# Two fused cross-attention layers: keys and queries stacked by way of DRAM, all context products made in one early pass

## What was changed

Keys and queries are no longer copied between partitions of SBUF. Each pair of split parts is written to DRAM in one DMA and read back into the stack, by 3 DMAs for keys and 6 for queries; the parity masks of the queries go, since `q_stack` is zeroed once and only the 16 rows of each parity are written. The context is split once, for both layers: `K(layer, pair)` and `V(layer, pair)` are all made in the prologue and in jobs 0 and 1, the values stay in `v_ctx`, and the keys wait in DRAM. The prologue fills no `k_stack` rows on GpSimd. Weight loads have another order, and from the sixth on all splits of layer 0 are made by GpSimd. In jobs 0 to 5 the row for the MLP is turned (`TY`) after the first scores of the next job, not at the end of its own. The value stationary has 17 columns a head instead of 32.

```diff
+LOADS = [WK0, WQ0, WV0, WK1, WV1, WO0, 4, 5, 6, 7, 8, 9, 10, 11, WQ1, WO1, 16, 17, 18, 19, 20, 21, 22, 23]
+SPLIT_ON_DVE = 5
...
+    key_dram = nc.dram_tensor("key_dram", (JOBS + PAIRS, P, 2, C * T), F32)
+    query_dram = nc.dram_tensor("query_dram", (2, P, 2, C * T), F32)
...
@@ SyncE
-            def stack_rows(stack, parts, done):
-                for r, part in enumerate(parts):
-                    for p in range(4):
-                        sp.dma_start(stack[32 * r:32 * r + 32, p].bitcast(F32), part[32 * p:32 * p + 32].bitcast(F32)).then_inc(done, 16)
+            def put_keys(*name):
+                n = key_number[name]
+                wait_drained(sp, *name)
+                src = k_parts[:, n % 2].rearrange("p h c n -> p h (c n)")
+                sp.dma_start(key_dram_of(name), src.bitcast(F32)).then_inc(keys_out[n % 2], 16)
...
+            def stack_keys(slot, name, done):
+                wait_keys_out(sp, key_number[name])
+                for r, part in enumerate((0, 0, 1)):
+                    src = key_dram_of(name)[:, part, :].rearrange("(p d) n -> d p n", d=32)
+                    dst = k_stack[32 * r:32 * r + 32, slot].rearrange("d p c n -> d p (c n)")
+                    sp.dma_start(dst.bitcast(F32), src).then_inc(done, 16)
...
             def stack_queries(j):
-                sp.wait_ge(o_full, 2 * j)
-                sp.wait_ge(q_split, 4 * (j + 1))
-                stack_rows(q_stack, (q_hi, q_lo, q_hi), q_stacked)
+                sp.wait_ge(queries_out, 16 * (j + 1))
                 if j > 0:
+                    sp.wait_ge(o_full, 2 * j)
                 else:
+                    sp.wait_ge(zeros_set, 2)
+                for r, part in enumerate((0, 1, 0)):
+                    for e in range(2):
+                        src = query_dram[j % 2, :, part, :].rearrange("(p e d) n -> e d p n", e=2, d=HD)[e]
+                        first = 32 * r + HD * e
+                        dst = q_stack[first:first + HD, e].rearrange("d p c n -> d p (c n)")
+                        sp.dma_start(dst.bitcast(F32), src).then_inc(q_stacked, 16)
...
@@ TensorE
             turn_inputs(0)
+            context_keys(0, 0)
             queries(0)
-            keys(0, 0)
-            values(0, 0)
+            context_values(0, 0)
+            context_keys(0, 1)
+            context_values(0, 1)
+            context_keys(1, 0)
+            context_values(1, 0)
             turn_inputs(1)
+            context_keys(1, 1)
+            context_values(1, 1)
             for j in range(JOBS):
...
+                if late_hidden(j - 1):
+                    turn_hidden(j - 1)
                 if more:
                     queries(j + 1)
+                if j == 0:
+                    context_keys(0, 2)
...
                 scores(j, 1, 0)
-                if more:
-                    keys(j + 1, 0)
                 scores(j, 1, 1)
+                if j == 0:
+                    context_values(0, 2)
+                    context_keys(1, 2)
+                if j == 1:
+                    context_keys(1, 3)
+                    context_values(1, 3)
                 if two:
-                    keys(j + 1, 1)
+                    latent_keys(j + 1)
+                if j > 1 and layer(j) == 0:
+                    mlp_down(j - 2, 2)
                 attend(j, 0)
                 attend(j, 1)
...
-                if two:
-                    values(j + 1, 0)
...
-                turn_hidden(j)
+                if not late_hidden(j):
+                    turn_hidden(j)
...
@@ VectorE: the queries' low part
-                for e in range(2):
-                    nc.vector.tensor_scalar(q_hi[:, e], q_raw[:], vec[:, V_PARITY + e:V_PARITY + e + 1], None, ALU.mult).then_inc(q_split, 1)
...
-                    nc.vector.scalar_tensor_tensor(q_lo[:, e], q_raw[:], vec[:, V_PARITY + e:V_PARITY + e + 1],
-                                                   q_hi[:, e].bitcast(F32), ALU.mult, ALU.subtract).then_inc(q_split, 1)
+                for c in range(C):
+                    ins = nc.vector.scalar_tensor_tensor(q_parts[:, 1, c, :], bank[:, c * T:c * T + T], col(layer(j), V_QB, c),
+                                                         q_parts[:, 0, c, :].bitcast(F32), ALU.add, ALU.subtract)
@@ GpSimd
-            nc.gpsimd.memset(k_stack[MASK_ROW:MASK_ROW + 2].bitcast(F32), 1.0).then_inc(ones_set, 1)
...
                 residual_base(j)
+                if j == 0:
+                    weights_lo(SPLIT_ON_DVE, 8)
...
                 hidden_rstd(j)
+                if j == 0:
+                    weights_lo(8, L0_LOADS)
                 if j + 2 < JOBS:
                     input_lo(j + 2)
-                    context_lo(j + 2)
```

More of the change, by code:

```diff
@@ L31 @@
 LAG = 3
[L35 to L38, removed]
+WQ0, WK0, WV0, WO0, WQ1, WK1, WV1, WO1 = 0, 1, 2, 3, 12, 13, 14, 15
+FC, PROJ = ((4, 6, 8, 10), (16, 17, 18, 19)), ((5, 7, 9, 11), (20, 21, 22, 23))
+LOADS = [WK0, WQ0, WV0, WK1, WV1, WO0, 4, 5, 6, 7, 8, 9, 10, 11, WQ1, WO1, 16, 17, 18, 19, 20, 21, 22, 23]
+SPLIT_ON_DVE = 5
+L0_LOADS, FIRST_L1_MLP, LAST_PROJ = 14, 16, 22
+SLOT = {WQ0: 0, WK0: 1, WV0: 2, WO0: 3, WK1: 4, WV1: 5, WQ1: 1, WO1: 2}
+for _ell in range(2):
+    for _i in range(SLICES):
+        SLOT[FC[_ell][_i]], SLOT[PROJ[_ell][_i]] = 6 + _i, 10 + _i
+SLOTS = 14
 V_INW, V_INB, V_QB, V_KB, V_VB, V_NW, V_NB, V_FCB = 0, 2, 4, 6, 8, 10, 12, 14
@@ L53, in sources, with keys_made @@
     return 1 + layer(j)
-def k_bursts_before(j):
-    return sum(sources(i) for i in range(j))
 def latents_before(j):
     return sum(layer(i) for i in range(j))
+def keys_made(n):
+    return C * n
 def ctx_slot(j):
@@ L79, in max_turn, with late_hidden @@
     return 2 * sources(j)
+def late_hidden(j):
+    return 0 <= j < JOBS - 2
 def burst_order():
-    order = [("TI", 0), ("Q", 0), ("K", 0, 0), ("V", 0, 0), ("TI", 1)]
+    order = [("TI", 0), ("K", 0, 0), ("Q", 0), ("V", 0, 0), ("K", 0, 1), ("V", 0, 1), ("K", 1, 0), ("V", 1, 0),
+             ("TI", 1), ("K", 1, 1), ("V", 1, 1)]
     for j in range(JOBS):
@@ L90, in burst_order @@
         order += score_bursts(j, 0)
+        order += [("TY", j - 1)] if late_hidden(j - 1) else []
         order += [("Q", j + 1)] if more else []
+        order += [("K", 0, 2)] if j == 0 else []
         order += [("H1", j - 1, 0)] if early else []
@@ L94, in burst_order @@
         order += score_bursts(j, 1, 0)
-        order += [("K", j + 1, 0)] if more else []
         order += [("H1", j - 1, 1)] if early else []
         order += score_bursts(j, 1, 1)
-        order += [("K", j + 1, 1)] if two else []
+        order += [("V", 0, 2), ("K", 1, 2)] if j == 0 else []
+        order += [("K", 1, 3), ("V", 1, 3)] if j == 1 else []
+        order += [("KL", j + 1)] if two else []
         order += shifted[0][:half] + [("TM", j, 1)] + shifted[0][half:] + shifted[1]
         order += [("TO", j, 0)]
+        order += [("V", 1, 2)] if j == 0 else []
         order += [("H1", j - 1, 0)] if j > 0 and not early else []
         order += [("TO", j, 1)]
+        order += [("K", 0, 3)] if j == 0 else []
         order += [("H1", j - 1, 1)] if j > 0 and not early else []
-        order += [("V", j + 1, 0)] if two else []
         order += [("TOT", j)]
+        order += [("V", 0, 3)] if j == 0 else []
         order += [("H1", j - 1, 2)] if j > 0 else []
@@ L109, in burst_order, with key_order @@
         order += [("TI", j + 2)] if j + 2 < JOBS else []
-        order += [("V", j + 1, sources(j + 1) - 1)] if more else []
-        order += [("TY", j)]
+        order += [("VL", j + 1)] if two else []
+        order += [("TY", j)] if not late_hidden(j) else []
     order += [("H1", JOBS - 1, i) for i in range(SLICES)]
     return order
+def key_order():
+    return [name for name in burst_order() if name[0] in ("K", "KL")]
 def xattn_kernel(nc, x, ctxT, weights, vectors, rows, ident, mask1, mask2, out):
     number = {name: n for n, name in enumerate(burst_order())}
+    key_number = {name: n for n, name in enumerate(key_order())}
+    load_number = {chunk: n for n, chunk in enumerate(LOADS)}
     exp_number = {}
@@ L140, in xattn_kernel @@
         in_lo = sb("in_lo", [P, C, T], F32R)
[L141 to L146, removed]
+        q_parts = sb("q_parts", [P, 2, C, T], F32R)
+        k_parts = sb("k_parts", [P, 2, 2, C, T], F32R)
+        q_stack = sb("q_stack", [P, 2, 4, C, T], F32R)
         k_stack = sb("k_stack", [P, 3, 4, C, T], F32R)
-        v_ones = sb("v_ones", [P, 2, 2, H, 32])
+        v_ctx = sb("v_ctx", [P, JOBS, 2, H, HD + 1])
+        v_lat = sb("v_lat", [P, 2, H, HD + 1])
         probs = sb("probs", [P, PT_RING, 4 * P])
@@ L290, in stack_context @@
             def stack_context(j):
-                slot = ctx_slot(j)
                 if j > 1:
                     sp.wait_ge(o_full, 2 * (j - 1))
-                wait_drained(sp, "K", j, 0)
+                slot, done = ctx_slot(j), ctx_stacked[j % 2]
+                stack_keys(slot, ("K", layer(j), j % PAIRS), done)
```

(133 more changed lines are left out.)

382 lines of the change are left out of this document (194 added, 188 removed).

## The program it belongs to

```python
# x (8,128,256), ctx (8,128,256), 16 heads of 16
# layer 0
y = layer_norm(x) * ln1_w + ln1_b
q, k, v = y @ q_w + q_b, ctx @ k_w + k_b, ctx @ v_w + v_b
h = softmax(q k^T / 4, masked) v @ cproj_w + cproj_b + x
x = h + gelu((layer_norm(h) * ln2_w + ln2_b) @ fc_w + fc_b) @ proj_w + proj_b
# layer 1: x are the latents
q, kv = x @ q_w + q_b, concat([ctx, x]) @ kv_w + kv_b
a = softmax(q k^T / 16, masked) v @ out_w + out_b + x
out = gelu((rmsnorm(a) * postnorm_w) @ w1 + b1) @ w2 + b2 + x
```

## Baseline

| | before |
|---|---|
| median of 3 runs | 334.02 us |
| profiled execution: its time / its span | 334.6 / 332.6 us |
| TensorE matmul busy | 281.6 us (85%) |
| VectorE busy | 225.2 us (68%) |
| ScalarE busy | 186.3 us (56%) |
| GpSimd busy | 111.5 us (34%) |
| DMA, mean over the span | 32.33 MB, 97 GB/s |
| mean granted TensorE clock | 0.959 |
| chain of waits, by engine | PE 54%, DVE 18%, issue 8%, ACT 8%, SPq 6%, DMA 4%, POOL 2% |

### Its profile

How to read it: one execution, slowest core, us unless ns; L and a number is a source line. 1 busy time by engine, 2 the same in 40 slices (tenths; PEclk the granted TensorE clock), 3 DMA queues, 4 the chain that set the end, 5 groups by cost and what they waited for, 6 DMA issues and landing times.

```text
span 332.6 us, 7002 instructions
## 1 busy us (share of the span) xinstructions
PE 281.6 (85%) x2640; PEld 250.8 (75%) x2640; DVE 225.2 (68%) x425; ACT 186.3 (56%) x355; POOL 111.5 (34%) x135
## 2 busy tenths in 40 slices
PE   0170973698989999999999999999999999999695
PEld 0070941695889889989986998769987799768584
DVE  4989596748647947765894459995798159734632
ACT  3049372436657856773857638786557733683231
POOL 6703020215025624640442404596442402310200
PEclk9997696759999999999999999999999999999999
DMA  6265126612473359258212651238203381000000
GB/s 208 80 212 142 52 61 187 137 32 51 98 168 133 82 117 259 75 125 218 57 36 63 170 118 34 65 99 230 56 1 94 75 218 33 3 33 2 2 32 32
DMA packets 18432, 32.33 MB, mean 97 GB/s; under 512 B 4824, under 2 KB 7520, under 8 KB 18400
## 3 DMA queue, kind: packets, MB, share of 16 engines
q1 hardware_dynamic: 16672, 29.14, 33.6%
q0 software_dynamic: 1728, 2.76, 3.2%
HBM read 10.19 MB, written 1.05 MB: 34 GB/s over the span
## 4 chain that ended last, share of the span: by engine, by line
PE 54%; DVE 18%; issue 8%; ACT 8%; SPq 6%; DMA 4%; POOL 2%; ACTq 0%; DVEq 0%; POOLq 0%
PE bank L379 22%; PE mlp_bank L379 10%; PE o_bank L503 7%; PE bank L469 6%; DVE neg_max L927 5%; PE bank L489 5%; SPq L288 4%; PE bank L416 3%; DVE x_norm L877 3%; ACT probs L731 2%; DVE w_lo L851 1%; PE bank L528 1%; DVE k_lo L913 1%; DMA q_stack<-q_hi 1%; DMA ident_sb<-ident 1%
## 5 line engine op out<-in xcount | busy, mean ns | idle before, releaser
L927 DVE TENSOR_REDUCE neg_max<-bank 128x2 f32<-128x512 f32 (+1 forms) x96 | 60.4, 683 | 16.4 <-PE bank L469 15.8
L751 ACT ACTIVATE gelu_raw<-bank,vec 128x256 f32<-128x256 f32 x64 | 27.0, 473 | 56.4 <-PE bank L379 55.9
L469 PE MATMUL bank<-k_stack,q_stack 97*128 97x128 f32 (+1 forms) x256 | 39.0, 300 | 9.4 <-DMA k_stack<-mask_bias 7.8
L469 PEld LDWEIGHTS bank<-k_stack,q_stack 97*128 97x128 f32 x256 | 35.2, 209 | 10.6 <-DVE q_stack L1024 8.0
L379 PE MATMUL mlp_bank<-w_hi,hid_hi 128*128 128x256 f32 x128 | 37.6, 294 | 3.1 <-DVE hid_lo L995 3.1
L489 PE MATMUL bank<-q_stack,k_stack 98*128 98x256 f32 x192 | 37.4, 307 | 1.8 <-DVE k_lo L913 1.0
L379 PE MATMUL bank<-y_hi,w_hi 128*128 128x256 f32 x128 | 37.4, 292 | 1.4 <-DVE y_lo L891 1.4
L731 ACT ACTIVATE probs<-bank 128x512 f32<-128x512 f32 x64 | 34.6, 613 | 6.1 <-PE bank L489 5.7
L503 PE MATMUL o_bank<-probs,v_ones 128*32 128x128 f32 x768 | 34.9, 282 | 2.8 <-ACT probs L731 2.0
L379 PE MATMUL bank<-y_hi,w_lo 128*128 128x256 f32 x128 | 36.2, 282 | 0.0
L379 PE MATMUL bank<-y_lo,w_hi 128*128 128x256 f32 x128 | 36.2, 282 | 0.0
(11 more groups left out here) (115 smaller groups left out, 723.9 us busy)
## 6 DMA issues: line engine op xcount, KB each, us to landing
q_stack<-q_hi SPq DMA_DIRECT2D x56, 128.0 KB, 3.3
w_raw<-weights SPq DMA_DIRECT2D x24, 256.0 KB, 3.9
k_stack<-k_hi SPq DMA_DIRECT2D x72, 64.0 KB, 2.3
q_stack<-q_lo SPq DMA_DIRECT2D x28, 128.0 KB, 3.5
ctx_raw<-ctxT SPq DMA_DIRECT2D x8, 256.0 KB, 2.8
k_stack<-k_lo SPq DMA_DIRECT2D x32, 64.0 KB
x_sb<-x SPq DMA_DIRECT2D x4, 256.0 KB, 3.0
k_stack<-k_hi POOLq DMA_DIRECT2D x16, 64.0 KB, 2.5
```

What stands on the lines that cost most here:

```text
L469: mm = pe.matmul(bank[:, at:at + n * P], q_stack[rows_, p, e, c, cols], k_stack[rows_, slots, p, c, cols], start=True, stop=True)
L751: nc.scalar.activation(gelu_raw[:, i % 2, f, :], bank[:, f * T:f * T + T], ACT.Gelu_apprx_tanh, bias=col(layer(j), V_FCB, 2 * i + f)).then ...
L927: nc.vector.tensor_reduce(neg_max[:, b, first:first + 2 * heads - 1:2], bank[:].rearrange("p (h n) -> p h n", h=heads), AX.X, ALU.max, neg ...
```

## Measured

Run time went up by 6.9%.

The changed kernel took 358.65 us (median of 4 runs, 354.04 to 359.95) against 333.91 us. The ratio is 1.069, with a 95% interval of 1.049 to 1.090: slower. TensorE is busy for 297.1 us with as many instructions as before (281.6 us), at a mean granted clock of 0.908 (0.959). VectorE fell from 225.2 to 184.3 us.

A forecast was written before the change was run, and what follows sets the result against it. The prediction took TensorE to bound most of the kernel, but not its opening. Its terms, 12 (jobs 2 to 6) + 3.5 (prologue) + 3 (job 0) + 2 (job 1), about 20 us, took 334.0 to 314 us, between 304 and 323.

The forecast's parts named there:

- That TensorE work which moves out of jobs 2 to 6 is worth its full price: Jobs 2 to 6: ten context products, 14.4 us of TensorE work, move into the opening; 12 us of gain counted.
- That the late turn takes ScalarE's hidden split and table load off the score phase: Score phase of layer 1: turning the MLP's row later takes both off it, VectorE's maxima stay; within the 12 us.
- That the split of the queries on VectorE falls to a third and lies mostly off the path: VectorE: the query split, 26.2 us in q_lo alone, falls to about a third, mostly off the path; not in the sum.
- Prologue, 3.5 us expected: Prologue: x_norm saves about 6 us, DRAM adds a landing; first scores near 29 us instead of 32.77, 3.5 us gained.
- The landing: Prologue: the way through DRAM adds one landing of 2 to 3 us, and six context products fill the wait.
- Job 0, 3 us of gain expected: Job 0: four more products (5.8 us) fill idle slices and weight splits leave VectorE; 3 us net gain.
- Job 1, 2 us of gain expected: Job 1: scores of job 2 waited for q_stack pieces issued singly by SyncE; six instead of twelve issues give 2 us.
- The forecast's way to the other side: Opening, jobs 0 and 1: queued DRAM trips and GpSimd's late splits give back 12 us or more, about 330; slower 0.04.
- the 12 us of jobs 2 to 6: Jobs 2 to 6: the gain counted for context products moved out, 14.4 us of work, and the late turn.

## Looking back

### Why the prediction was wrong

The forecast was 314 us, 20 us faster; measured was a ratio of 1.069, 23 us slower. **The main cause is that the PSUM bank which holds the next job's queries comes free later, and TensorE, which goes round six banks in a fixed order, stops at it in five of the eight jobs.** Two parts of the change do that. The MLP's row is turned behind the first scores, just ahead of the queries, so ScalarE, which splits this row and loads its table (1.28 us) before it reads the queries, comes to them 8.1 us behind the first scores instead of 6.2 (job 5); and VectorE now reads that bank after ScalarE, where ScalarE alone used to empty it. In the profile TensorE waits 11.8 us for it, up to 3.4 us at once, and runs at half clock behind the longest waits.

Of the 6.9% lost, turning the row at the end of its job again gave back 2.3 points. With that done, putting the weight splits back on VectorE gave 0.8, and with both done, letting ScalarE alone drain the queries' bank gave 2.7, down to a ratio of 1.011. The late turn alone, put into the old kernel, cost 2.0 points (1.0 to 3.1). In this order the two parts that hold the bank account for 5.0 of the 6.9 points. With the weight splits undone first (351.15 us), turning the row back gave only 1.0 (347.40 us), so the bank's share is 3.7 to 5.0 points, that of the weight splits 0.8 to 2.1, and 1.1 are left.

Point by point, by the length of the stages in the two traces:

- **That TensorE work which moves out of jobs 2 to 6 is worth its full price: wrong, and the step that failed.** The forecast read a busy share of nine tenths and more as the bound. Ten products of 12 matmuls (14.4 us) left these jobs, of which I counted 12 us; the jobs became 11.1 us longer. With ten useless products put back into the kernel that had the late turn and GpSimd's splits undone, the time rose by 3.8 us (up to 9 within the intervals), not 14.4. With the queries' bank mended as well, jobs 2 to 6 took 172.3 us against 177.7 in the old kernel: the moved products bought 5.4 us, at most. At least in part TensorE had been busy because the products stood where it would else have waited. The values' product is one: without it TensorE waits 0.93 us in each of jobs 4 to 6 ahead of the last turn of the heads' outputs, and with a useless product in its place it didn't. This step explains the gain that did not come; the loss in its place is that of the next two.
- **That the late turn takes ScalarE's hidden split and table load off the score phase: the sign was wrong.** They stood ahead of the queries' read in the old kernel too, since ScalarE came to them only in the next job; the late turn has them start later. In the score phase of job 5 the split starts 4.0 us behind the first scores (224.02 against 220.05 us); in the old kernel it started 2.0 us behind them (201.31 against 199.30).
- **That the split of the queries on VectorE falls to a third and lies mostly off the path, priced at nothing: right in busy time, wrong in what it left out.** The old low part took 26.2 us in all, the new one 7.0 us, and VectorE went from 225.2 to 184.3 us busy. No run shows a gain from that: the old form had been slow but had held no bank. The new form reads PSUM and frees the bank: 0.9 us of work that nobody had waited for became the release of a bank.
- **Prologue, 3.5 us expected, 1.2 us measured.** The fill of k_stack is gone and x_norm takes 0.74 us, not 7.28, as forecast. TensorE's first matmul starts at 7.33 us instead of 14.77. The landing was mis-sized: I gave the way through DRAM 2 to 3 us; here the write of the queries took 3.0 us and the six reads of them 4.7 to 8.8 us to land, with the DMA engines busy for 75% of the prologue, and the first scores waited for the last of these reads. The context's third and fourth loads are issued behind them, and VectorE's first maxima started at 37.07 us, later than before (33.90).
- **Job 0, 3 us of gain expected, 4.0 us of loss measured.** The four extra products did fill idle time (10.2 us idle before, 6.9 after), but TensorE was busy for 7.4 us more where I counted 5.8, at a granted clock of 0.69. That the work would run in a stretch of low clock (0.75 before) was in the page, and left out of the sum. In this job the 8 KB DMA with the row of maxima took 5.0 us to land, 1.8 us before, with the DMA engines busy for 69% of the job instead of 45%; TensorE waited 1.3 us for it here, and 3.4 us in the kernel with the late turn, the weight splits and VectorE's drain undone (335.63 us).
- **Job 1, 2 us of gain expected, 11.3 us of loss measured.** The forecast's way to the other side named GpSimd's six late weight splits, as a thing that holds back the maxima, and DRAM trips that queue up; it kept the 12 us of jobs 2 to 6 and so ended at 330. The splits did cost time, another way: they take 7.47 us, the input's low part comes after them, and TensorE waits 4.9 us for it. Ahead of that it waits 3.6 us at the late turn for the hidden norm, whose two instructions took 2.61 us beside the splits. That wait is no new one: with the turn at the end of job 0 it was 4.4 us, in the kernel with both parts undone. That the old kernel's wait for the queries' stack ahead of the scores of job 2 would go was right, but this was 0.9 us of TensorE's time (at 98.4 us) and not the 2 I counted.

The Trainium skill, page "SBUF — State Buffer", section "Who interferes with whom", says that a tensor_scalar of VectorE in a two-port mode and a GpSimd instruction exclude one another from a shared port. The trace agrees in direction: VectorE's two tensor_scalar instructions of the hidden norm took 2.61 us beside GpSimd's weight splits, 1.66 us beside one split of the input, and 0.73 us with none. The page "TensorE: Matmul & The Clock Gate", section "A second HAM failure mode: psum-queue depth-cycling", says that short idles from cycling through PSUM banks can make the clock fall again and again. The trace agrees: in jobs 4 to 6 the mean granted clock was 0.96 with waits of 2.3 to 3.4 us for the queries' bank and 1.00 once they were gone. With waits of 0.8 to 1.2 us it was 1.00 in two of the three jobs.

What stays open: how much of the last 1% is the way through DRAM and how much the four products in job 0 was not tried apart. In the kernel that keeps only these two, prologue and job 1 are no longer than before, job 0 is 6.9 us longer and jobs 2 to 6 5.4 us shorter, so what is left to explain lies in job 0. The lists of waits show none from job 1 on for a stack read from DRAM, but the slower landing of the maxima in job 0 may be a cost of the DRAM traffic, which no run shows. The run that let ScalarE alone drain the bank also moved VectorE's split behind the second maxima, and how much of the 2.7 points is that order is open as well. The ratios carry intervals of about one point each, that of the changed kernel two. So the 2.3 points of the late turn are just clear of noise and the 2.7 of the drain clearly, the 0.8 and 1.0 aren't.

### What to carry to other kernels

In a kernel with one fixed order and a ring of PSUM banks, ask of every instruction that reads a bank who frees it and which matmul needs it next; moving a read to a faster form, or putting another engine's work ahead of it, can cost more than the busy time it saves. A TensorE that is nine tenths busy isn't proven to be the bound: the product you take out may be what covers a wait, and a run with useless work in its place tells this. In this kernel, work that was moved into the opening ran at the opening's clock, 0.69 in job 0.

### What was not expected of the hardware

Behind waits of 2.3 to 3.4 us on TensorE in jobs 4 to 6 the granted clock fell to half, though TensorE had been busy nearly without a break before. That adds to each wait: TensorE was busy for 36.4 to 36.8 us in these jobs, and for 35.5 to 35.7 us in the same work once the waits were gone. Reads of 256 KB from DRAM into 32 partitions of the key stack took 7.1 us at the median, where the old copies of 64 KB within SBUF had taken 2.3 us; four times the bytes in one DMA saved issues, not landing time.
